# Key-value sums as split products of stacked key parts, one step late, in ten of sixteen blocks

### Which function is being tuned?

```python
x = _ln(x, ln1_w, ln1_b)
qk = _silu(x @ Wqk.T + bqk)
v = _silu(x @ Wv.T + bv)
heads = qk[..., None, :] * gamma + beta            # four heads of 64
quad_q, lin_q, quad_k, lin_k = map(_rope, ...)
...
lin_kv = jnp.einsum('bgnd,bgne->bde', lk, vg) / n  # 64 x 512, summed over 4096 tokens
lin_out = jnp.einsum('bgnd,bde->bgne', lq, lin_kv)
```

### Which lines change?

`split(g)` holds for blocks 0 to 6 and 12 to 14. For these, VectorE splits the keys into a high and a low part (`khl`, fp32r, side by side: 128 columns), ScalarE writes a rounded copy of the values (`vh`) and VectorE the rest (`vl`). TensorE multiplies `khl` by `vh` (high and low keys in one product, into 128 rows of the bank) and the high keys by `vl`. It does so behind the next block's values instead of ahead of the turn of the heads. At the end of a batch the two halves of the bank are added, through one more ScalarE copy and one more VectorE addition. The other six blocks keep the fp32 product; in the second batch a product with zeros first opens all 128 rows.

```diff
@@ -96,6 +96,9 @@
         at = sb("at", [P, S], F32, c1)
         lq = sb("lq", [P, S], F32R, c1)
         wg = sb("wg", [P, KD, H], F32, c1)
+        khl = sb("khl", [P, TB, 2 * QK], F32R, c1)
+        vh, vl = sb("vh", [P, TB, H], F32R, c1), sb("vl", [P, TB, H], F32R, c1)
+        kv_b = prod[0][:, :, :, :].rearrange("p t h d -> p (t h d)")
         kvd, kvl = sb("kvd", [P, H], F32R, c1), sb("kvl", [P, H], F32R, c1)
 
         wo = sb("wo", [P, KH, D], F32, c1)
...
@@ -282,6 +285,14 @@
             return [0 <= m - s < NB for s in range(LAG + 1)]
 
         LAST = NC - 1
+
+        def split(g):
+
+            return not NB <= g < NB + LAG and g % NB < NB - 1
+
+        def splits(g):
+
+            return sum(split(i) for i in range(g))
 
         def laid(g, t):
...
@@ -720,6 +731,10 @@
             def step_a(g, m):
                 if m < NB - 1:
                     x_out(g + 1, 5)
+                if m > 0 and split(g - 1):
+                    act.wait_ge(p_kv, (g - 1) * TB)
+                    act.wait_ge(a_v, g * TB)
+                    nc.scalar.activation(vh[:, :, :], vt[(g - 1) % 2][:, :, :], ACT.Copy).then_inc(a_vh, 1)
                 query_high(g, m)
                 if m < NB - 1:
                     silu_u(g + 1, 5)
...
@@ -731,8 +746,10 @@
             def last_a(b):
 
                 act.wait_ge(p_kv, (b + 1) * (NB * TB))
+                nc.scalar.activation(kv_b[0:QK, :], bank[7][QK:2 * QK, :], ACT.Copy).then_inc(a_kvb, 1)
+                act.wait_ge(d_kvs, b + 1)
                 for q in range(2):
-                    nc.scalar.activation(kvd[q * QK:(q + 1) * QK, :], bank[7][0:QK, :], ACT.Copy, scale=1.0 / S).then_inc(a_kvd, 1)
+                    nc.scalar.activation(kvd[q * QK:(q + 1) * QK, :], kv_b[QK:2 * QK, :], ACT.Copy, scale=1.0 / S).then_inc(a_kvd, 1)
 
             def split_w(e, q):
...
@@ -1020,7 +1037,10 @@
                 m = g % NB
                 if m >= 2:
 
-                    dve.wait_ge(p_kv, (g - 1) * TB)
+                    if split(g - 2):
+                        dve.wait_ge(d_kl, splits(g - 1))
+                    else:
+                        dve.wait_ge(p_kv, (g - 1) * TB)
                 a1, a2 = hd[:, :, :, 0:HALF], hd[:, :, :, HALF:QK]
                 c_, s_ = (w[:, bass.ds(m * TB, TB), :].unsqueeze(2).to_broadcast([P, TB, 4, HALF]) for w in (cos, sin))
                 dve.wait_ge(g_hd, g + 1)
...
@@ -1033,6 +1053,19 @@
                 nc.vector.tensor_tensor(h1, h1, prod[0][:, :, :, :], ALU.subtract)
                 nc.vector.tensor_tensor(h2, h2, prod[1][:, :, :, :], ALU.add) \
                     .then_inc(d_head, 1)
+
+            def key_split(g):
+
+                k_ = hr[g % 2][:, :, 3, :]
+                dve.wait_ge(p_kv, g * TB)
+                nc.vector.tensor_copy(khl[:, :, 0:QK], k_).then_inc(d_kh, 1)
+                dve.wait_ge(d_kh, splits(g) + 1)
+                nc.vector.tensor_tensor(khl[:, :, QK:2 * QK], k_, khl[:, :, 0:QK].bitcast(F32), ALU.subtract).then_inc(d_kl, 1)
+
+            def value_low(g):
+
+                dve.wait_ge(a_vh, splits(g) + 1)
+                nc.vector.tensor_tensor(vl[:, :, :], vt[g % 2][:, :, :], vh[:, :, :].bitcast(F32), ALU.subtract).then_inc(d_vl, 1)
 
             def q_and_k(g):
...
@@ -1140,10 +1173,14 @@
             def step_a(g, m):
                 if g == NB + LAG:
                     slots(NB - 1, 2, TB * E)
+                if m > 0 and split(g - 1):
+                    key_split(g - 1)
                 q_and_k(g)
                 q_low(g)
                 if m < NB - 3:
                     x_stats(g + 3)
+                if m > 0 and split(g - 1):
+                    value_low(g - 1)
                 if m < NB - 1:
                     rotate(g + 1)
                 scores(g)
...
@@ -1151,8 +1188,10 @@
                     x_scale(g + 3)
 
             def last_a(b):
+                dve.wait_ge(a_kvb, b + 1)
+                nc.vector.tensor_tensor(kv_b[QK:2 * QK, :], bank[7][0:QK, :], kv_b[0:QK, :], ALU.add).then_inc(d_kvs, 1)
                 dve.wait_ge(a_kvd, b * 2 + 2)
-                nc.vector.scalar_tensor_tensor(kvl[QK:2 * QK, :], bank[7][0:QK, :], 1.0 / S, kvd[0:QK, :].bitcast(F32),
+                nc.vector.scalar_tensor_tensor(kvl[QK:2 * QK, :], kv_b[QK:2 * QK, :], 1.0 / S, kvd[0:QK, :].bitcast(F32),
                                                ALU.mult, ALU.subtract).then_inc(d_kvl, 1)
 
             def split_w(e, q):
...
@@ -1547,10 +1586,22 @@
                 m = g % NB
                 if g == 0:
                     pe.wait_ge(s_dve, SET["gb"])
+                if not split(g):
+                    for t in range(TB):
+                        pe.wait_ge(a_v, g * TB + (t + 1))
+                        if m == 0 and t == 0:
+                            nc.tensor.matmul(bank[7][:, :], ones_r[QK:QK + 32, :], vb_r[QK:QK + 32, :], start=True, stop=False,
+                                             skip_group_check=True)
+                        nc.tensor.matmul(bank[7][0:QK, :], hr[g % 2][:, t, 3, :], vt[g % 2][:, t, :], start=False,
+                                         stop=(m == NB - 1 and t == TB - 1), skip_group_check=True).then_inc(p_kv, 1)
+                    return
+                pe.wait_ge(d_kl, splits(g) + 1)
+                pe.wait_ge(d_vl, splits(g) + 1)
                 for t in range(TB):
-                    pe.wait_ge(a_v, g * TB + (t + 1))
-                    nc.tensor.matmul(bank[7][0:QK, :], hr[g % 2][:, t, 3, :], vt[g % 2][:, t, :], start=(m == 0 and t == 0),
-                                     stop=(m == NB - 1 and t == TB - 1), skip_group_check=True).then_inc(p_kv, 1)
+                    nc.tensor.matmul(bank[7][:, :], khl[:, t, :], vh[:, t, :], start=(m == 0 and t == 0), stop=False,
+                                     skip_group_check=True)
+                    nc.tensor.matmul(bank[7][0:QK, :], khl[:, t, 0:QK], vl[:, t, :], start=False, stop=False,
+                                     skip_group_check=True).then_inc(p_kv, 1)
 
             def turn_heads(g, m):
...
@@ -1600,7 +1651,7 @@
                     pe.wait_ge(d_lg, NB)
                 if m < NB - 1:
                     turn_x(g + 1, 5)
-                if m > 0:
+                if m > 0 and not split(g - 1):
                     add_kv(g - 1)
                 if g == NB + LAG:
                     count(NB - 1, 2, TB * E)
...
@@ -1608,6 +1659,8 @@
                 if m < NB - 1:
                     queries(g + 1, 5)
                 values(g, m)
+                if m > 0 and split(g - 1):
+                    add_kv(g - 1)
                 score_products(g)
 
             def last_a(b):
```

More of the change, by code:

```diff
@@ L199, in build_program @@
         st_xt, ld_xt, st_vt, ld_vt = ([sem(f"{n}{i}") for i in range(2)] for n in ("st_xt", "ld_xt", "st_vt", "ld_vt"))
-        a_sd, a_xt, a_u, a_ta, a_v, a_vb, a_kvd = (sem(n) for n in ("a_sd", "a_xt", "a_u", "a_ta", "a_v", "a_vb", "a_kvd"))
-        d_stat, d_rs, d_prod, d_head, d_tab, d_at, d_kvl = (sem(n) for n in (
-            "d_stat", "d_rs", "d_prod", "d_head", "d_tab", "d_at", "d_kvl"))
+        a_sd, a_xt, a_u, a_ta, a_v, a_vb, a_vh, a_kvb, a_kvd = (sem(n) for n in ("a_sd", "a_xt", "a_u", "a_ta", "a_v", "a_vb", "a_vh", "a_kvb", "a_kvd"))
+        d_stat, d_rs, d_prod, d_head, d_tab, d_at, d_kvl, d_kh, d_kl, d_vl, d_kvs = (sem(n) for n in (
+            "d_stat", "d_rs", "d_prod", "d_head", "d_tab", "d_at", "d_kvl", "d_kh", "d_kl", "d_vl", "d_kvs"))
         g_xn, g_gam, g_hd = sem("g_xn"), sem("g_gam"), sem("g_hd")
```

### Where does the old version spend its time?

The page is one execution under the profiler, slowest core; times in us unless marked ns, Lnnn a source line. Parts: engine busy times, 40 slices in busy tenths (PEclk is TensorE's granted clock), DMA queues, the critical chain, the costliest instruction groups (busy, mean ns, idle before and its releaser), DMA issues.

```text
span 1724.0 us, 30065 instructions
## 1 busy us (share of the span) xinstructions
PE 1576.4 (91%) x10831; PEld 1363.7 (79%) x10831; DVE 1002.1 (58%) x3034; ACT 942.4 (55%) x1740; POOL 967.0 (56%) x730
## 2 busy tenths in 40 slices
PE   5999999978999999899989999999999999999920
PEld 4555776754557777899989999999999999999920
DVE  5553248888941477776545555555555555555557
ACT  2663366554543656676445555555555555555545
POOL 3441015676885137544636777776776767776630
PEclk9999999977999999999999999999999999999965
DMA  4324144544556245464456767866876775766566
GB/s 162 129 104 177 74 147 167 189 150 157 216 183 237 88 158 178 148 196 150 131 197 167 159 151 160 178 152 152 195 179 154 194 158 153 163 148 142 115 174 245
DMA packets 176371, 279.11 MB, mean 162 GB/s; under 512 B 38459, under 2 KB 123879, under 8 KB 170589
## 3 DMA queue, kind: packets, MB, share of 16 engines
q1 hardware_dynamic: 107088, 193.91, 34.3%
q0 software_dynamic: 63168, 73.94, 20.4%
q10 hardware_dynamic: 5968, 9.34, 2.0%
HBM read 144.47 MB, written 186.52 MB: 192 GB/s over the span
## 4 chain that ended last, share of the span: by engine, by line
PE 71%; DVE 11%; ACT 8%; issue 4%; POOL 3%; DMA 3%; ACTq 0%; POOLq 0%; SPq 0%; DVEq 0%
PE bank L1522 14%; PE bank L1520 14%; PE bank L1521 14%; PE bank L1688 5%; PE bank L1578 5%; PE bank L1620 4%; PE bank L1738 3%; PE bank L1706 3%; PE bank L1552 2%; ACT yt L982 2%; DVE st L992 2%; ACT row L793 1%; PE bank L1725 1%; DVE x2r L1474 1%; PE bank L1541 1%
## 5 line engine op out<-in xcount | busy, mean ns | idle before, releaser
L641 POOL DMA_INDIRECT y_d<-eo,sx x320 | 501.8, 1568 | 237.6 <-ACT eo L952 123.1
L1520 PE MATMUL bank<-eh,wh 128*128 128x256 f32 x1536 | 451.5, 294 | 0.0
L1522 PE MATMUL bank<-eh,wl 128*128 128x256 f32 x1536 | 436.1, 284 | 0.0
L1521 PE MATMUL bank<-el,wh 128*128 128x256 f32 x1536 | 435.7, 284 | 0.0
L514 POOL DMA_INDIRECT xe_d<-row,dsti x256 | 270.4, 1056 | 106.1 <-issue 73.4
L1521 PEld LDWEIGHTS bank<-el,wh 128*128 128x128 f32 x1536 | 296.2, 193 | 0.0
L1520 PEld LDWEIGHTS bank<-eh,wh 128*128 128x128 f32 x1536 | 296.2, 193 | 0.0
L1522 PEld LDWEIGHTS bank<-eh,wl 128*128 128x128 f32 x1536 | 295.3, 192 | 0.0
L1171 DVE TENSOR_TENSOR hf<-bank,sa 128x512 f32<-128x512 f32 x192 | 132.3, 689 | 187.3 <-ACT sa L750 187.3
L750 ACT ACTIVATE sa<-bank 128x512 f32<-128x512 f32 x192 | 114.5, 597 | 219.4 <-PE bank L1522 219.3
L1520 PE MATMUL bank<-wh,hh 128*128 128x256 f32 x768 | 218.1, 284 | 1.4 <-DVE hl L1176 1.4
(11 more groups left out here) (198 smaller groups left out, 2799.0 us busy)
## 6 DMA issues: line engine op xcount, KB each, us to landing
xg<-xe_d SPq DMA_DIRECT2D x160, 289.0 KB, 3.3
wld<-in_w SPq DMA_DIRECT2D x96, 256.0 KB, 4.8
vt_d<-vt SPq DMA_DIRECT2D x16, 1024.0 KB, 3.9
vt<-vt_d SPq DMA_DIRECT2D x16, 1024.0 KB, 7.7
xa<-in_x SPq DMA_DIRECT2D x16, 512.0 KB, 4.1
xt_d<-xt SPq DMA_DIRECT2D x16, 512.0 KB, 3.7
xt<-xt_d SPq DMA_DIRECT2D x16, 512.0 KB, 5.4
xb<-in_x SPq DMA_DIRECT2D x16, 512.0 KB, 5.4
```

The costliest lines, as they stand in the source:

```text
L641: pool.indirect_dma_start(y_d, bass.IndirectOffsetOnAxis(ap=sx[buf][:, t, 0:1], axis=0), eo[buf][:, t, :], None, bounds_check=NT - 1, oob_ ...
L1520: nc.tensor.matmul(dst_, ah, bh, start=start, stop=False, **kw)
L1521: nc.tensor.matmul(dst_, ah, bl, start=False, stop=False, **kw)
L1522: return nc.tensor.matmul(dst_, al, bh, start=False, stop=stop, **kw)
```

### What were the times without the change?

| | |
|---|---|
| time, median of three runs | 1723.37 us (1722.96 to 1724.31) |
| the profiled execution: its time, its span | 1725.77 us, 1724.0 us |
| mean granted TensorE clock | 0.963 |
| busy share TensorE, VectorE, ScalarE, GpSimd | 91%, 58%, 55%, 56% |
| share of the chain that ended last: TensorE, VectorE, ScalarE | 71%, 11%, 8% |
| the key-value products (line 1552) in that chain | 2% |
| first phase of batch 1, from block 1 on | 50.2 to about 161 us |
| steps 12 to 15 of batch 2, first phase alone | 451.4 to about 518 us |

### What was predicted before the run?

TensorE sets the pace until VectorE's loop comes to the front in steps 1 to 4. Terms 1.2 - 2.5 + 2.0 - 1.4 + 1.0 gave about +0.3 us: 1724 us, range 1715 to 1731.

### What happened to the run time?

New time over old: 1.0069, so slower.

The changed kernel takes 1736.36 us, the median of five runs (1736.22 to 1740.32), beside 1724.31 us for the kernel before, timed along with it. The ratio is 1.0069, with a 95% interval of 1.0054 to 1.0085: about 12 us slower. The profiled execution is the longest of the five, 1740.32 us, with a span of 1738.5 us.

What follows compares the result with a forecast made beforehand.

Steps and rivals of the forecast that it cites:

- The products' length: First-phase block steps: eight one-pass products take about 2.0 us on TensorE where four fp32 ones held it 3.65 us.
- VectorE's loop in steps 1 to 4: First batch: low values between statistics and rotation lengthen VectorE's round from 15.78 to 16.1 us, +1.2 us over four steps.
- Steps 5 to 7: First batch, steps without statistics: -1.0, -1.2 and -0.3 us, part of TensorE's saving being lost to waiting for scores.
- The second batch: Its three changed steps: +2.0 us in the first, about 1.4 us given back by the other two.
- steps 14 and 15: The other two changed steps of the second batch: together they give back about 1.4 us.
- step 13: Second batch's first changed step: the wait for the rotation grows and the products come on top, +2.0 us.
- The merge of the two halves: Before the second phase: the longer merge costs about 0.5 us per batch.
- The rival on the faster side: Low part fits VectorE's x-load wait; most steps gain 1 to 1.5 us, near 1713 us; faster by over 0.2%: 0.27.

Runs made afterwards that it cites:

- another execution of the same code: The changed kernel with SyncE's x load and last-block value store issued before the wait for the late products, steps 13 and 14 unaltered: 1736.37 us, ratio 1.0058.

### Why was the prediction wrong?

The forecast was 1724 us, no change within 0.2%; the kernel took 1736.36 us, 0.69% more, outside the range of 1715 to 1731.

The main cause of the outcome is the VectorE subtraction that makes the low part of the values, together with the late place of the products. With the place alone, the products still whole and in fp32, the kernel took 1738.8 us, 1.0071 of before: about 12 us for the place. With the late place, the short products and everything else, but without that subtraction, it took 1723.8 us, 0.999 of before: the short products, with all else that goes with them, earn about 14 us (1.0071 to 0.999) and so pay for the place. The subtraction then adds 0.0079, between 13 and 14 us, and that is what the kernel is slower by; between the two profiles it is 13.8 us, 9.2 of them in the block steps of the first batch. Each ratio has an interval of 0.1 to 0.2% to either side, so the terms hold to 3 or 4 us. They don't simply add up from the kernel before: the same extra work beside the old products in their old place cost only 4.8 us. In the first batch, where no product waits for it then, it cost 0.6 us; in the second, steps 12 to 15 were 8.3 us longer in that profile.

- **The products' length** was right: eight take 2.0 us, where four held TensorE for 3.6.
- **VectorE's loop in steps 1 to 4** was the right mechanism and too small a size. The forecast was 16.1 us a step, +1.2 us in all. Measured were 17.2, 16.3, 16.3 and 16.3 us, +2.8 us: TensorE waits 1.4 to 1.9 us for the low values. Half of the excess is step 1: the subtraction, put at 2.4 us, took 3.3 there and 2.3 to 2.6 in the other three. Without the subtraction these steps took 15.1, 14.7, 14.2 and 14.7 us, so it is what keeps the saving from arriving.
- **Steps 5 to 7** were to give back 2.5 us and gave 1.4 (step 5 -1.2, step 6 -0.4, step 7 +0.2): the turn of the heads waits for VectorE's rotation and scores, which the fp32 products had covered. In other executions TensorE also fell to half clock in step 7, and the first phase was 1.6 us longer.
- **The second batch is the step that failed.** The prediction let TensorE set the pace in steps 14 and 15, the other two changed steps, and put +2.0 us on step 13 and -1.4 us on these two. Measured were +3.5, -1.0 and +4.6 us, and -0.5 in step 12: 73.1 for 66.4 us. Before, TensorE did set the pace, but with little to spare: the rotation of block 15, which had waited 7.2 us for GpSimd, was done only 1.1 us before TensorE came to it. GpSimd scatters rows for the routing between its normalization and its heads, and hardly rests. With the products gone from in front of the turn of the heads, TensorE waits for that path, and the subtraction on VectorE lengthens it: 34.2 us between the ends of the heads of blocks 13 and 15 became 37.6 (36.3 in another execution of the same code), and were 34.1 with the subtraction left out. The place alone, without the subtraction, gave 36.8, by another way: there GpSimd waited 1.5 and 1.3 us for queries that TensorE made late. From the end of the heads of block 15 to the second phase it was 17.6 us and became 21.2: 2.4 us are the late products, and most of the other 1.3 us stands behind an empty wait of 3.4 us, where TensorE runs at half clock.
- **The merge of the two halves** was to cost 0.5 us per batch. It cost nothing that can be seen: with the change in the first batch alone, the second batch, which still merges, came from its first gate to its first output product in 14.5 us, against 14.4 before.
- **Not seen at all:** the loads for the second phase wait for block 14's (and block 6's) product. Made one step late, it held back a store and the next load in SyncE's queue, and the first step of the second phase took 3.7 us more in the second batch, 0.8 in the first. With the x load and the store put ahead of the wait for these products the stretch shrank by 2.0 and 0.8 us, but the kernel's ratio was 1.0058 with an interval of 1.0042 to 1.0073, against 1.0069, so how much of it the kernel feels is open.
- **The rival on the faster side**, that the subtraction fits into VectorE's wait for the x load and the kernel ends near 1713 us, did not happen: the subtraction stands behind the statistics, that is behind that wait of 3.7 us, not in it. In step 3 the rounded copy was ready 1.4 us before the wait began, so it could have stood there. No run tried that, and it would have lain beside GpSimd's heads, whose first operation took 3.5 us in place of 2.4 where the subtraction ran beside it (step 5).

What stays open: how the 12 us of the place divide between the empty waits, the half clock and the late loads. Filling the waits with products of zeros kept the clock up in steps 13 and 15 and gained nothing (1.0073), but step 14 then waited 3.2 us and fell to half clock, so what the half clock costs by itself is open too.

### What carries over to other kernels?

Before shortening an engine's work, ask in each stage which engine would set the pace next, and how little it has to spare: here VectorE's loop in the first batch, with 2.1 us, and GpSimd's path in the second, with 1.1 us, which the prediction left out. An instruction that stands in front of a wait fills it for nothing; moved behind, it costs its full length, and whatever waits for its result (a load, a buffer, a store next in the same queue) moves too. Helper work is worth trying in the helper's own wait, which no run here did, and should be looked at beside what GpSimd does at that moment.

### What did the runs show of the hardware?

A VectorE subtraction of 128x2048 elements with both inputs in SBUF, and GpSimd's instructions beside it, hold each other up. Alone the subtraction takes 2.29 us (step 7 of the changed kernel), beside the normalization 3.03; the normalization takes 4.18 us in place of 2.15, and one indirect scatter 1.9 to 2.7 us in place of 0.97. Beside scatters the subtraction itself keeps its 2.29 us. In step 5, where it starts 1.0 us ahead of GpSimd's heads, it keeps 2.29 us and their first operation takes 3.48 in place of 2.36; in step 1, where it starts behind them, it takes 3.29. With the subtraction left out, no scatter of steps 13 and 14 took over 1.6 us. VectorE's rotation, whose operations have two inputs too, does the same: a scatter beside it took 2.61 us in the kernel before. The Trainium skill, SBUF — State Buffer, section "Who interferes with whom", says that a VectorE instruction with two SBUF inputs contends with a GpSimd instruction that reads SBUF, and calls the port pair that they share an exclusive lock. The trace agrees for the normalization, 4.18 us for 2.15, and for the heads, 3.48 for 2.36. The page infers that such an instruction leaves GpSimd's making of DMA descriptors alone; the scatters of 2.36 us beside it here were held up all the same, and whether at reading their indices or at making descriptors no run here tells.

TensorE fell to half clock behind waits of 4.1 and 3.4 us (granted clock 0.84 in steps 13 and 15). In step 7 it did so behind two waits of 0.8 us each in two other executions (values 8.4 and 8.7 us in place of 7.0), and not in the profile of the changed kernel, which had the same two waits.
